# Row maxima of attention scores: one four-bank maximum per query tile in place of two double-buffered two-bank maxima

## The chip, the cores and the metric

One core of one Trainium2 chip. Times are device microseconds (us) of one execution of the whole program. The engines are TensorE (PE in the views; PEld is its weight load), VectorE (DVE), ScalarE (ACT), GpSimd (POOL) and SyncE (SP), which here issues the DMAs. Matmuls write to PSUM, which has eight banks of 512 float32 per partition; DVE and ACT read them there.

## The reference, cut to what matters

A pre-norm decoder layer: self-attention, then cross-attention to a context, then a mixture of experts, each added to x. The change lies in the cross-attention, whose softmax needs the maximum of every row of scores:

```python
scores = jnp.einsum('bhsr,bhlr->bhsl', q_r, k_r)   # 4 batches, 16 heads, 256 queries, 1601 keys
attn = jax.nn.softmax(scores, axis=-1)
ctx_c = jnp.einsum('bhsl,bld->bhsd', attn, kv_rope)
```

## The kernel before, in words

Four heads of one batch are a **group** (`C` = 1,024 query rows, eight tiles of 128: `QT` = 8); there are `G` = 16 groups, four for each batch. The 1,601 keys are `KT` = 13 key tiles of 128 (the last has 65).

**Two passes over the scores.** The first pass finds an approximate maximum for each query row, the second computes the scores transposed (keys on partitions), subtracts the maximum as one more row of the contraction, takes exponentials and multiplies by the values. The first pass runs one group ahead of the second, woven into it.

**First pass** (`max_chunk`, on PE L420 to L433, on DVE L1081 to L1086). A query tile against all keys is 128 x 1,608 scores: keys 0 to 803 (`SPLIT`) lie in the lower 64 rows of `kcat`, keys 804 to 1,607 in the upper 64, and a matmul takes `CW` = 402 of them. L430 uses the lower 64 rows of the array and L432 the upper 64, so the two run side by side and fill two banks. So a query tile is two **chunks** of two matmuls each, and a group has `NCHUNK` = 16. Even chunks go to banks 4 and 5, odd ones to banks 6 and 7, and PE waits on `s_mrd` for chunk c - 2 only (L426): it may fill one pair of banks while DVE reads the other. DVE reduces each chunk to a column of `mxp` (L1086); after the 16th `reduce_chunks` (L1088, semaphore `s_mx`) takes the larger of each two into `mx`, PE transposes `mx` (L437), `max_rows` (L1094) writes the negated row, and SP moves it by DMA into the query operand, for which `scores` of the next group waits (L387).

**The order of the main loop** is written out by hand. For each group g and key tile kt PE runs `scores(g, kt)` (L385, L388, four matmuls into banks 0 and 1), `context` of the key tile before (L400, bank 2), the chunks of group g + 1 that the table `CHUNKS` (L264) puts beside this key tile, at kt = 2 `add_up` of the group before (L444), and at kt = 5 and 8 of some groups four transposes of the next batch's keys (L372); the transposition of the maxima follows at kt = 11, and the projection of the queries of group g + 2 at kt = 12, into bank 6. DVE, which works strictly in the order of its program, has at each key tile: at kt = 4 the reciprocals of the group before (`reciprocal_sum`, L1121 and L1122), at kt = 6 and 9 of some groups the low part of the next keys (`key_low`, L1077), on even kt an addition of exponentials (`add_even`, L1111 and L1114), and then the chunks. ACT takes the exponentials (L760), POOL adds the odd key tiles (L992) and joins the two sums (L998).

**Group 0's maxima** come ahead of the main loop, in a list of jobs in which PE, ACT and DVE all follow the same order (`late`, L167). M.i is a chunk; the letters around it (D, E, A, W: products of weights; LT2: transposes of tokens; QP: projection of queries) are jobs of PE that ACT reads out. MX, MT and MR are the last steps of the maxima.

```python
264        CHUNKS = (0, 2, 1, 2, 1, 2, 1, 2, 2, 2, 1, 0, 0)
```

Of the kernel before, what the change touches and what calls it, by code (L numbers as in the profile page):

```python
# [21 lines left out]
B, S, D = 4, 256, 256  # L22
L, DC = 1601, 64
H, HK, DQ, R = 16, 128, 192, 64
E, I = 16, 176
P = 128
# [5 lines left out]
UNITS = 4  # L32
G = B * UNITS
C = 4 * S
QT = C // P
CW = 402
SPLIT = 2 * CW
NCHUNK = QT * 2
SHARED = 2 * I
NE = E * I // P  # L40
assert NE * P == E * I and NE % 2 == 0
# [9 lines left out]
def build(nc, x, ctxk, rope, wqkv, bqk, bvo, wout, wq, wkcq, wqr, wkr, wkckv, wo, gate, ffw, consts, out):  # L51
    f32, f32r = mybir.dt.float32, mybir.dt.float32r
    ACT, AX = mybir.ActivationFunctionType, mybir.AxisListType
    es = ExitStack()
    with es:
        def sb(name, shape, dt=f32):
            return es.enter_context(nc.sbuf_tensor(name, shape, dt))

        def sem(name):
            return es.enter_context(nc.semaphore(name))  # L60
# [48 lines left out]
        kcos = sb("kcos", [P, 2, KT, DC])  # L109
        kt2 = sb("kt2", [P, KT, DC])  # L110
        kvn = sb("kvn", [P, 2, KT, DC])
        mxp = sb("mxp", [P, QT, 2])
        mx = sb("mx", [P, QT])
        mrow = sb("mrow", [QT, 2, 2, P], f32r)
        arr = sb("arr", [P, 11264], f32r)
        Q1 = arr[:, 0:2048].rearrange("p (s n) -> p s n", s=2)
        Q2 = arr[:, 2048:4096].rearrange("p (s n) -> p s n", s=2)
        kcat = arr[:, 4096:7424].rearrange("p (s n) -> p s n", s=2)
# [22 lines left out]
        ps = es.enter_context(nc.psum_tensor("ps", [P, 8, 512], f32))  # L141
# [9 lines left out]
        for n in names:  # L151
# [13 lines left out]
                   QK.4 QK.5 N.0 T.0 QK.6 N.1 T.1 C.0 QK.7 C.1 V.2 O.0 S.2 O.1 N.2 S.3 V.3 N.3 T.2 E.0 D.4 T.3 C.2  # L165
                   K.0 E.1 C.3 D.5 K.1 O.2 D.6 K.2 O.3 LN2.0 D.7 E.2 K.3 E.3 A.0 LE2.0 A.1 D.8"""
        late = """D.9 LN2.1 D.10 LT2.0 LT2.1 LE2.1 A.2 QP.0 E.4 A.3 D.11 M.0 D.12 M.1 E.5 M.2 D.13 M.3 A.4 M.4 E.6 M.5 A.5  # L167
                  M.6 D.14 M.7 LT2.2 M.8 D.15 M.9 LT2.3 W.0 M.10 E.7 M.11 M.12 A.6 M.13 A.7 M.14 M.15 MX.0 W.1 W.2
                  MT.0 MR.0 QP.1 W.3"""
        early, late = ([(a, int(b)) for a, b in (w.split(".") for w in text.split())] for text in (early, late))  # L170
        jobs = early + late
        OTHER = ("LN1", "LN2", "LE1", "LE2", "QP", "M", "MX", "MT", "MR", "N")
        evac_by = {"LT1": "act", "QK": "act", "V": "dve", "S": "act", "T": "act", "C": "dve", "O": "dve", "D": "act",
                   "E": "act", "A": "act", "W": "act", "LT2": "act", "K": "dve"}
        bank_jobs = [j for j in jobs if j[0] not in OTHER]
# [34 lines left out]
        s_qlo = sem("s_qlo")  # L210
        s_mch = sem("s_mch")
        s_mrd = sem("s_mrd")
        s_mx = sem("s_mx")
        s_mt = sem("s_mt")
        s_mrow = sem("s_mrow")
        s_mq = sem("s_mq")
# [44 lines left out]
        GATE_BANK = {0: 4, 1: 4, 2: 6, 3: 6}  # L261
        N0 = 2 * NS
        PAIRS = NE // 2 - 1
        CHUNKS = (0, 2, 1, 2, 1, 2, 1, 2, 2, 2, 1, 0, 0)  # L264
        KPREP_AT = {(1, 5): 0, (1, 8): 1, (2, 5): 2, (2, 8): 3}
        assert sum(CHUNKS) == NCHUNK

# [95 lines left out]
        def _(pe):  # L363
            mm = nc.tensor.matmul
# [53 lines left out]
                last.then_inc(s_qp, 1)  # L418

            def max_chunk(g, i):  # L420
                c = NCHUNK * g + i
                if i == 0:
                    pe.wait_ge(s_qlo, 2 * g + 1)
                if i == 1:
                    pe.wait_ge(s_qlo, 2 * g + 2)
                if i >= 2 or g:  # L426
                    pe.wait_ge(s_mrd, c - 1)
                t, half = divmod(i, 2)
                b2, at = (g // UNITS) % 2, half * CW
                mm(ps[:, 4 + 2 * (c % 2), 0:CW], Q1[0:64, g % 2, t * P:(t + 1) * P],  # L430
                   kcat[0:64, b2, at:at + CW], start=True, stop=True)
                mm(ps[:, 5 + 2 * (c % 2), 0:CW], Q1[64:128, g % 2, t * P:(t + 1) * P],  # L432
                   kcat[64:128, b2, SPLIT + at:SPLIT + at + CW], start=True, stop=True).then_inc(s_mch, 1)  # L433

            def transpose_max(g):
                pe.wait_ge(s_mx, g + 1)
                nc.tensor.transpose(ps[0:QT, 3, 0:P], mx[:, :], ident[:, :]).then_inc(s_mt, 1)  # L437

            def add_up(g):
# [8 lines left out]
            for kind, i in jobs:  # L448
# [12 lines left out]
                if kind in ("LT1", "LT2"):  # L461

                    k, half = i % 2, i // 2
# [3 lines left out]
                    for t in range(4):  # L467
                        last = nc.tensor.transpose(ps[:, bk, t * P:(t + 1) * P], xn[:, half, t, k * P:(k + 1) * P], ident[:, :])
# [563 lines left out]
        def _(dve):  # L1032
# [48 lines left out]
            def max_chunk(g, i):  # L1081
                dve.wait_ge(s_mch, NCHUNK * g + i + 1)
                if i == 0 and g:
                    dve.wait_ge(s_mx, g)
                t, half = divmod(i, 2)
                V.reduce_max(mxp[:, t, half:half + 1], ps[:, 4 + 2 * half:6 + 2 * half, 0:CW], AX.XY).then_inc(s_mrd, 1)  # L1086

            def reduce_chunks(g):  # L1088
                dve.wait_ge(s_mrd, NCHUNK * (g + 1))
                if g:  # L1090
                    dve.wait_ge(s_mt, g)
                V.reduce_max(mx[:, :], mxp[:, :, :], AX.X).then_inc(s_mx, 1)

            def max_rows(g):  # L1094
                dve.wait_ge(s_mt, g + 1)
# [28 lines left out]
            for kind, i in jobs:  # L1124
                j = (kind, i)
                if kind == "LN1":
                    arrived(dve, f"x{i}")
                    layer_norm(i, i)
                elif kind == "LN2":
                    layer_norm(2 + i, i)  # L1130
                elif kind == "QP":
                    query_low(i)
                elif kind == "M":
                    max_chunk(0, i)
                elif kind == "MX":
                    reduce_chunks(0)
                elif kind == "MR":
                    max_rows(0)
                elif kind in ("MT", "LE1", "LE2"):
                    pass  # L1140
                elif kind == "S":
                    dve.wait_ge(s_bank, filled[j])
                    if i >= 2:
                        dve.wait_ge(s_probs, i - 1)
                    link(V.reduce_max(smx[:, i % 2, 0, :], ps[:, bank_of[j], :].rearrange("p (q k) -> p q k", q=2), AX.X))
                    V.tensor_scalar(smx[:, i % 2, 1, :], smx[:, i % 2, 0, :], -D ** -0.5, None, ALU.mult).then_inc(s_smax, 1)
                elif kind == "N":

                    evacuated(dve, ("S", i))
                    link(V.reciprocal(smx[:, i % 2, 3, :], smx[:, i % 2, 2, :]))  # L1150
                    for q in range(2):
                        ins = V.tensor_scalar(pr[:, i % 2, q, :], pr[:, i % 2, q, :], smx[:, i % 2, 3, q:q + 1], None, ALU.mult)
                    ins.then_inc(s_probs, 1)
                elif kind == "K":
                    dve.wait_ge(s_khi, KHI[i + 1])
                    for rows, lo, hi in key_parts(i):
                        ins = V.tensor_tensor(kcat[other(rows), 0, lo:hi], ps[0:64, bank_of[j], lo - 4 * P * i:hi - 4 * P * i],
                                              khs[0:64, 0, lo:hi].bitcast(f32), ALU.subtract)
                    ins.then_inc(s_evac["dve"], 1)
                elif evac_by[kind] == "dve":  # L1160
                    dve.wait_ge(s_bank, filled[j])
                    bk = ps[:, bank_of[j], :]
                    if kind == "V":
                        if i == 0:
                            dve.wait_ge(loads["bias"], 32)
                        ins = V.tensor_tensor(v_sb[:, 2 * i:2 * i + 2, :], bk.rearrange("p (t n) -> p t n", t=2),
                                              bvo_sb[:, 0:1, :].broadcast_to([P, 2, D]), ALU.add)
                    elif kind == "C":
                        if i >= 2:
                            dve.wait_ge(s_bank, filled[("O", i - 2)])  # L1170
                        ins = V.tensor_copy(cxT[:, i % 2, :, :], bk.rearrange("p (k n) -> p k n", k=2))
                    elif kind == "O":
                        xt = x_sb[:, 2 * i:2 * i + 2, :]
                        link(V.tensor_tensor(xt, xt, bk.rearrange("p (t n) -> p t n", t=2), ALU.add))
                        ins = V.tensor_tensor(xt, xt, bvo_sb[:, 1:2, :].broadcast_to([P, 2, D]), ALU.add)
                    ins.then_inc(s_evac["dve"], 1)
                    if kind == "O":
                        evacuated(dve, j)


            for g in range(G):
                for kt in range(KT):
                    if kt == 4 and g:
                        reciprocal_sum(g - 1)
                    if prepares_keys(g, kt - 1):
                        key_low(g // UNITS + 1, KPREP_AT[g % UNITS, kt - 1])
                    if kt % 2 == 0:
                        add_even(g, kt)
                    if g + 1 < G:
                        for i in chunks_beside(kt):  # L1190
                            max_chunk(g + 1, i)
                    if kt == 10 and g + 1 < G:
                        reduce_chunks(g + 1)
                    if kt == 11 and g + 1 < G:
                        max_rows(g + 1)
                    if kt == KT - 1 and g + 2 < G:
                        query_low(g + 2)
# [217 lines left out]
```

## Time and profile before

| | |
|---|---|
| median of 3 runs | 958.88 us (957.88 to 959.88) |
| profiled execution, its own time | 958.09 us |
| span of the profiled execution | 956.2 us |
| PE, DVE, ACT, POOL busy | 933.3, 617.8, 416.7, 328.3 us |
| granted TensorE clock, mean | 0.999 of full speed |
| prologue / main loop / experts | about 0 to 106, 106 to 677, 677 to 956 us |

A row of a timeline gives the start of an instruction in us from the start of the span, how long it lasted, engine, line, operation, output <- input by the program's names, shape and count; in brackets the idle time of the engine before it and what ended that. Instructions of one line that follow each other are merged into one row (x2, x5). PE's matmuls are pipelined, so their durations overlap; the time that a piece of work costs PE is read from one start to the next. In a row of a group of instructions "xcount | busy us, mean ns" is followed by the idle time of the engine ahead of them.

### The profile page before, as it was taken

To read this page: it belongs to the slowest core of one execution; us is meant where nothing else is said; L and a number is where in the kernel's file an instruction comes from. 1 tells how busy PE (TensorE), PEld (TensorE's weight loads), DVE (VectorE), ACT (ScalarE), POOL (GpSimd) and SP (SyncE) were. 2 spreads that over 40 slices of the span, in tenths; PEclk is the share of its full clock that TensorE was granted. 3 is DMA by queue.
4 is the path that set the end of the run, shared out by engine and by line. 5 is a ranking of instruction groups with operands and counts; after the bars stand their busy time and mean duration, and the time that the engine had idled before them with its cause. 6 is when DMAs were issued, how large, how long until landed. Compare 5 with 4: busy or idle time off the path is not lost.

```text
span 956.2 us, 12068 instructions
## 1 busy us (share of the span) xinstructions
PE 933.3 (98%) x4284; PEld 530.5 (55%) x4284; DVE 617.8 (65%) x820; ACT 416.7 (44%) x754; POOL 328.3 (34%) x160
## 2 busy tenths in 40 slices
PE   6999999999999999999999999999999999999997
PEld 3776544444443444443444444443678777777776
DVE  4357678788787787787887787783355444444444
ACT  3345444554544544545555445445235333333332
POOL 3200065353356344356353343345211111111120
PEclk9999999999999999999999999999999999999999
DMA  9120000000000000000000000000111111111111
GB/s 314 65 89 1 19 1 1 1 1 0 19 1 1 1 1 1 19 1 0 1 1 1 2 1 0 1 1 1 39 38 39 39 58 38 58 38 58 38 38 45
DMA packets 8877, 25.65 MB, mean 27 GB/s; under 512 B 1440, under 2 KB 1952, under 8 KB 8736
## 3 DMA queue, kind: packets, MB, share of 16 engines
q1 hardware_dynamic: 8832, 25.06, 8.0%
q8 instruction: 27, 0.44, 0.2%
q14 instruction: 18, 0.15, 0.1%
HBM read 23.87 MB, written 1.05 MB: 26 GB/s over the span
## 4 chain that ended last, share of the span: by engine, by line
PE 83%; DVE 8%; POOL 4%; issue 3%; ACT 1%; DMA 1%; DVEq 0%; SPq 0%; POOLq 0%; ACTq 0%
PE ps L400 17%; PE ps L630 14%; PE ps L385 11%; PE ps L654 8%; PE ps L388 8%; PE ps L430 7%; DVE mxp L1086 3%; PE ps L598 3%; PE ps L416 2%; PE ps L642 2%; DVE big L1114 2%; PE ps L444 2%; PE ps L522 2%; PE ps L476 1%; POOL big L992 1%
## 5 line engine op out<-in xcount | busy, mean ns | idle before, releaser
L760 ACT ACTIVATE big<-ps 128x512 f32<-128x512 f32 (+1 forms) x416 | 225.5, 594 | 251.7 <-PE ps L388 249.6
L1086 DVE TENSOR_REDUCE mxp<-ps 128x1 f32<-128x804 f32 x256 | 244.5, 989 | 64.4 <-PE ps L432 64.1
L400 PE MATMUL ps<-big,kvn 128*64 128x512 f32 (+1 forms) x832 | 224.2, 617 | 0.0
L992 POOL TENSOR_TENSOR big<-big 128x1024 f32<-128x1024 f32 x64 | 152.2, 2378 | 169.3 <-ACT big L760 169.3
L385 PE MATMUL ps<-arr 128*128 128x512 f32 (+1 forms) x416 | 185.0, 445 | 1.2 <-DVE arr L1068 1.0
L388 PE MATMUL ps<-arr 128*128 128x512 f32 (+1 forms) x416 | 164.2, 395 | 0.8 <-DMA arr<-mrow 0.8
L630 PE MATMUL ps<-arr 128*128 128x512 f32 x600 | 146.1, 392 | 0.3 <-issue 0.2
L1114 DVE TENSOR_TENSOR big<-big 128x1024 f32<-128x1024 f32 (+1 forms) x80 | 104.6, 1308 | 37.6 <-ACT big L760 34.8
L385 PEld LDWEIGHTS ps<-arr 128*128 128x128 f32 (+1 forms) x416 | 76.3, 183 | 85.1 <-issue 50.7
L630 PEld LDWEIGHTS ps<-arr 128*128 128x128 f32 x600 | 109.5, 188 | 21.6 <-issue 0.4
L1020 POOL TENSOR_TENSOR arr<-big,arr 128x768 fp32r<-128x768 f32 x25 | 45.9, 1836 | 203.2 <-ACT arr L874 203.2
L430 PEld LDWEIGHTS ps<-arr 64*128 64x128 f32 x256 | 42.2, 184 | 132.0 <-DVE mxp L1086 88.3
L989 POOL TENSOR_TENSOR big<-big 128x1024 f32<-128x1024 f32 x16 | 38.1, 2383 | 191.7 <-ACT big L760 191.7
L430 PE MATMUL ps<-arr 64*128 64x402 f32 x256 | 94.3, 416 | 2.4 <-DVE mxp L1086 1.3
L432 PE MATMUL ps<-arr 64*128 64x402 f32 x256 | 94.5, 417 | 0.0
L1238 DVE TENSOR_TENSOR big<-big,ps 128x512 f32<-128x512 f32 x46 | 31.6, 688 | 85.7 <-PE ps L630 85.7
L654 PE MATMUL ps<-arr 128*128 128x256 f32 x600 | 84.1, 289 | 1.7 <-DVE arr L1258 1.0
L400 PEld LDWEIGHTS ps<-big,kvn 128*64 128x64 f32 (+1 forms) x832 | 41.3, 134 | 75.6 <-issue 69.5
L388 PEld LDWEIGHTS ps<-arr 128*128 128x128 f32 (+1 forms) x416 | 76.7, 184 | 11.1 <-DMA arr<-mrow 1.1
L654 PEld LDWEIGHTS ps<-arr 128*128 128x128 f32 x600 | 74.4, 189 | 13.3 <-issue 11.9
L901 ACT ACTIVATE arr<-big 128x512 fp32r<-128x512 f32 x46 | 29.0, 631 | 105.5 <-DVE big L1246 102.1
L1258 DVE TENSOR_TENSOR arr<-big,arr 128x512 fp32r<-128x512 f32 x46 | 31.9, 692 | 32.2 <-ACT arr L901 31.4
(139 smaller groups left out, 860.7 us busy)
## 6 DMA issues: line engine op xcount, KB each, us to landing
big<-in_ffw SPq DMA_DIRECT2D x25, 448.0 KB, 3.3
big<-in_wq SPq DMA_DIRECT2D x4, 512.0 KB, 13.2
big<-in_wo SPq DMA_DIRECT2D x4, 512.0 KB, 5.4
kraw<-in_ctxk SPq DMA_DIRECT2D x4, 416.0 KB, 3.7
big<-in_wkcq SPq DMA_DIRECT2D x4, 384.0 KB, 12.4
x_sb<-in_x SPq DMA_DIRECT2D x2, 512.0 KB, 6.3
out<-x_sb SPq DMA_DIRECT2D x4, 256.0 KB, 2.1
kcos<-in_rope SPq DMA_DIRECT2D x1, 832.0 KB, 17.1
```

The lines of the kernel that those rows point to most:

```text
L385: mm(ps[0:m, half, :], kcat[:, b % 2, kt * P:kt * P + m], Q1[:, g % 2, cols], start=True, stop=False)
L388: mm(ps[0:m, half, :], khs[:, b % 2, kt * P:kt * P + m], Q2[:, g % 2, cols], start=False, stop=True).then_inc(s_sc, 1)
L400: last = mm(ps[64 * r:64 * r + 64, 2, :], kvn[0:m, (g // UNITS) % 2, kt, :], probs[0:m, n % 4, r * 512:r * 512 + 512], start=kt == 0, stop ...
L430: mm(ps[:, 4 + 2 * (c % 2), 0:CW], Q1[0:64, g % 2, t * P:(t + 1) * P], kcat[0:64, b2, at:at + CW], start=True, stop=True)
L432: mm(ps[:, 5 + 2 * (c % 2), 0:CW], Q1[64:128, g % 2, t * P:(t + 1) * P], kcat[64:128, b2, SPLIT + at:SPLIT + at + CW], start=True, stop=Tr ...
L630: last = mm(ps[:, bank, :], w[:, slot, at:at + P], a[:, k, tok], start=m == 0, stop=m == len(terms) - 1)
L654: last = mm(o, a[:, parity, t * P:(t + 1) * P], w[:, slot, at:at + D], start=first and m == 0 and tile % 2 == 0, stop=final and m == 2, sk ...
L760: acts(probs[0:m, n % 4, half * 512:half * 512 + 512], ps[0:m, half, :], ACT.Exp).then_inc(s_exp, 1)
L992: nc.gpsimd.tensor_tensor(accP, accP, probs[:, n % 4, :], ALU.add).then_inc(s_addP, 1)
L1020: nc.gpsimd.tensor_tensor(wlo[:, slot, 0:FW - P], wring[:, slot, 0:FW - P], whi[:, slot, 0:FW - P].bitcast(f32), ALU.subtract).then_inc(s_ ...
L1086: V.reduce_max(mxp[:, t, half:half + 1], ps[:, 4 + 2 * half:6 + 2 * half, 0:CW], AX.XY).then_inc(s_mrd, 1)
L1114: V.tensor_tensor(a[0:m], a[0:m], probs[0:m, n % 4, :], ALU.add).then_inc(s_addD, 1)
```

## The change

A query tile is now one piece: four matmuls fill banks 4 to 7, and one DVE instruction takes the maximum over the four banks, straight into `mx`. `NCHUNK` is 8, `mxp`, `reduce_chunks`, its job MX and `s_mx` are gone. PE waits for the read of the piece before (`s_mrd` of all earlier ones) ahead of each new one. The first piece of a group waits for all of `query_low`, where the first chunk waited for its first instruction only. The tables are redone: `CHUNKS` has one piece at kt = 1 to 7 and 9, `late` has M.0 to M.7.

```diff
-NCHUNK = QT * 2
+NCHUNK = QT
...
         late = """D.9 LN2.1 D.10 LT2.0 LT2.1 LE2.1 A.2 QP.0 E.4 A.3 D.11 M.0 D.12 M.1 E.5 M.2 D.13 M.3 A.4 M.4 E.6 M.5 A.5
-                  M.6 D.14 M.7 LT2.2 M.8 D.15 M.9 LT2.3 W.0 M.10 E.7 M.11 M.12 A.6 M.13 A.7 M.14 M.15 MX.0 W.1 W.2
-                  MT.0 MR.0 QP.1 W.3"""
+                  D.14 M.6 LT2.2 D.15 M.7 LT2.3 W.0 E.7 A.6 A.7 W.1 MT.0 W.2 MR.0 QP.1 W.3"""
...
-        CHUNKS = (0, 2, 1, 2, 1, 2, 1, 2, 2, 2, 1, 0, 0)
+        CHUNKS = (0, 1, 1, 1, 1, 1, 1, 1, 0, 1, 0, 0, 0)
...
             def max_chunk(g, i):
-                c = NCHUNK * g + i
                 if i == 0:
-                    pe.wait_ge(s_qlo, 2 * g + 1)
-                if i == 1:
                     pe.wait_ge(s_qlo, 2 * g + 2)
-                if i >= 2 or g:
-                    pe.wait_ge(s_mrd, c - 1)
-                t, half = divmod(i, 2)
-                b2, at = (g // UNITS) % 2, half * CW
-                mm(ps[:, 4 + 2 * (c % 2), 0:CW], Q1[0:64, g % 2, t * P:(t + 1) * P],
-                   kcat[0:64, b2, at:at + CW], start=True, stop=True)
-                mm(ps[:, 5 + 2 * (c % 2), 0:CW], Q1[64:128, g % 2, t * P:(t + 1) * P],
-                   kcat[64:128, b2, SPLIT + at:SPLIT + at + CW], start=True, stop=True).then_inc(s_mch, 1)
+                if i or g:
+                    pe.wait_ge(s_mrd, NCHUNK * g + i)
+                b2 = (g // UNITS) % 2
+                for half in range(2):
+                    at = half * CW
+                    mm(ps[:, 4 + half, 0:CW], Q1[0:64, g % 2, i * P:(i + 1) * P],
+                       kcat[0:64, b2, at:at + CW], start=True, stop=True)
+                    last = mm(ps[:, 6 + half, 0:CW], Q1[64:128, g % 2, i * P:(i + 1) * P],
+                              kcat[64:128, b2, SPLIT + at:SPLIT + at + CW], start=True, stop=True)
+                last.then_inc(s_mch, 1)
 
             def transpose_max(g):
-                pe.wait_ge(s_mx, g + 1)
+                pe.wait_ge(s_mrd, NCHUNK * (g + 1))
...
             def max_chunk(g, i):
                 dve.wait_ge(s_mch, NCHUNK * g + i + 1)
                 if i == 0 and g:
-                    dve.wait_ge(s_mx, g)
-                t, half = divmod(i, 2)
-                V.reduce_max(mxp[:, t, half:half + 1], ps[:, 4 + 2 * half:6 + 2 * half, 0:CW], AX.XY).then_inc(s_mrd, 1)
-
-            def reduce_chunks(g):
-                dve.wait_ge(s_mrd, NCHUNK * (g + 1))
-                if g:
                     dve.wait_ge(s_mt, g)
-                V.reduce_max(mx[:, :], mxp[:, :, :], AX.X).then_inc(s_mx, 1)
+                V.reduce_max(mx[:, i:i + 1], ps[:, 4:8, 0:CW], AX.XY).then_inc(s_mrd, 1)
...
-                    if kt == 10 and g + 1 < G:
-                        reduce_chunks(g + 1)
```

## Rows read from the trace of the kernel before

**Rows 1.** Page, part 1: busy time, share of the span, instructions.

```profile
PE 933.3 (98%) x4284; PEld 530.5 (55%) x4284; DVE 617.8 (65%) x820; ACT 416.7 (44%) x754; POOL 328.3 (34%) x160
```

**Rows 2.** Page, part 4: the chain that ended last, by engine.

```profile
PE 83%; DVE 8%; POOL 4%; issue 3%; ACT 1%; DMA 1%; DVEq 0%; SPq 0%; POOLq 0%; ACTq 0%
```

**Rows 3.** Timeline, PE, main loop, group 8: kt 3's chunks to the start of kt 6.

```profile
405.66 0.45 PE L430 MATMUL ps<-arr 64*128 64x402 f32 x1
...
405.96 0.34 PE L430 MATMUL ps<-arr 64*128 64x402 f32 x1
...
406.22 0.50 PE L385 MATMUL ps<-arr 128*128 128x512 f32 x1
...
408.36 0.45 PE L430 MATMUL ps<-arr 64*128 64x402 f32 x1
...
408.74 0.50 PE L385 MATMUL ps<-arr 128*128 128x512 f32 x1
...
410.88 0.44 PE L430 MATMUL ps<-arr 64*128 64x402 f32 x1
...
411.47 0.45 PE L430 MATMUL ps<-arr 64*128 64x402 f32 x1
...
411.85 0.50 PE L385 MATMUL ps<-arr 128*128 128x512 f32 x1
```

**Rows 4.** Groups of instructions by line and shape: the two PSUM maxima of DVE.

```profile
L1086 DVE TENSOR_REDUCE mxp<-ps 128x1 f32<-128x804 f32 x256 | 244.5, 989 | 64.4 <-PE ps L432 64.1
...
L1145 DVE TENSOR_REDUCE smx<-ps 128x2 f32<-128x512 f32 x4 | 2.8, 690 | 2.9 <-PE ps L490 2.9
```

**Rows 5.** Timeline, DVE and ACT, same stretch as rows 3.

```profile
406.16 1.90 DVE L1086 TENSOR_REDUCE mxp<-ps 128x1 f32<-128x804 f32 x2 [2.06 <-PE ps L432]
...
407.97 0.68 DVE L1121 TENSOR_TENSOR big<-big,ps 128x512 f32<-128x512 f32 x1
...
409.30 1.22 DVE L1114 TENSOR_TENSOR big<-big 128x1024 f32<-128x1024 f32 x1
...
410.43 2.83 DVE L1086 TENSOR_REDUCE mxp<-ps 128x1 f32<-128x804 f32 x3
...
412.70 1.09 ACT L760 ACTIVATE big<-ps 128x512 f32<-128x512 f32 x2 [2.02 <-PE ps L388]
```

**Rows 6.** Timeline, group 5, kt 6, where keys are prepared.

```profile
303.45 0.47 PE L385 MATMUL ps<-arr 128*128 128x512 f32 x1
...
305.81 1.23 DVE L1114 TENSOR_TENSOR big<-big 128x1024 f32<-128x1024 f32 x1 [0.28 <-ACT big L760]
...
306.95 0.99 DVE L1086 TENSOR_REDUCE mxp<-ps 128x1 f32<-128x804 f32 x1
```

**Rows 7.** Waits: who waited for whom, total us, times, longest.

```profile
PEld ps L444 <- POOL big L998: 3.2, 3, 1.1
```

**Rows 8.** Timeline, prologue, PE and DVE: group 0's maxima and what follows.

```profile
80.74 1.39 DVE L1070 TENSOR_TENSOR arr<-ps,arr 64x512 fp32r<-64x512 f32 x2
...
81.76 0.44 PE L430 MATMUL ps<-arr 64*128 64x402 f32 x1
...
82.14 1.10 PE L522 MATMUL ps<-big 128*96 128x256 f32 x4
...
83.18 0.44 PE L430 MATMUL ps<-arr 64*128 64x402 f32 x1
...
93.71 0.66 PE L468 MATMUL ps<-ident,xn 128*128 128x128 f32 x4
...
97.20 4.60 DVE L1086 TENSOR_REDUCE mxp<-ps 128x1 f32<-128x804 f32 x5 [0.40 <-PE ps L432]
...
100.06 0.45 PE L430 MATMUL ps<-arr 64*128 64x402 f32 x1 [0.27 <-DVE mxp L1086]
...
102.43 1.89 PE L416 MATMUL ps<-hT,A_sb 128*128 128x256 f32 x8
```

**Rows 9.** Windows: busy us of PE, PEld, DVE, ACT, POOL; granted clock, DMA.

```profile
82.00:102.00 20.00, 19.71 (x134) 12.48 (x134) 15.82 (x18) 7.75 (x16) 0.00 (x0) 1.00 0.00 1
```

**Rows 10.** Timeline, PE, the first matmuls of the kernel.

```profile
8.93 1.99 PE L522 MATMUL ps<-big 128*96 128x256 f32 x4 [8.93 <-DMA big<-in_wq]
```

More of the change, by code:

```diff
@@ L111, in build @@
         kvn = sb("kvn", [P, 2, KT, DC])
-        mxp = sb("mxp", [P, QT, 2])
         mx = sb("mx", [P, QT])
@@ L167, in build @@
         late = """D.9 LN2.1 D.10 LT2.0 LT2.1 LE2.1 A.2 QP.0 E.4 A.3 D.11 M.0 D.12 M.1 E.5 M.2 D.13 M.3 A.4 M.4 E.6 M.5 A.5
-                  M.6 D.14 M.7 LT2.2 M.8 D.15 M.9 LT2.3 W.0 M.10 E.7 M.11 M.12 A.6 M.13 A.7 M.14 M.15 MX.0 W.1 W.2
-                  MT.0 MR.0 QP.1 W.3"""
+                  D.14 M.6 LT2.2 D.15 M.7 LT2.3 W.0 E.7 A.6 A.7 W.1 MT.0 W.2 MR.0 QP.1 W.3"""
         early, late = ([(a, int(b)) for a, b in (w.split(".") for w in text.split())] for text in (early, late))
         jobs = early + late
-        OTHER = ("LN1", "LN2", "LE1", "LE2", "QP", "M", "MX", "MT", "MR", "N")
+        OTHER = ("LN1", "LN2", "LE1", "LE2", "QP", "M", "MT", "MR", "N")
         evac_by = {"LT1": "act", "QK": "act", "V": "dve", "S": "act", "T": "act", "C": "dve", "O": "dve", "D": "act",
@@ L212, in build @@
         s_mrd = sem("s_mrd")
-        s_mx = sem("s_mx")
         s_mt = sem("s_mt")
@@ L1134, in _ @@
                     max_chunk(0, i)
-                elif kind == "MX":
-                    reduce_chunks(0)
                 elif kind == "MR":
```

## The prediction, made before the changed kernel ran

> **What bounds the kernel now.** Read first the busy shares: PE is busy for 98% of the span, DVE for 65% [rows 1]. A busy matmul engine can still hide waits, as its ends are modelled, so next comes the chain that ended last: PE holds 83% of it, DVE 8% [rows 2]. The kernel is as long as PE's program, plus the places where PE waits for someone. Work taken from DVE is therefore worth nothing by itself; what counts is what a piece of the first pass costs PE, and whether PE has to wait for its bank.
>
> Both are read from the timeline of PE, from one start to the next, in group 8 [rows 3]. A main-loop step without chunks is scores and context: from the scores of kt 4 (406.22) to its chunk (408.36) is 2.14 us. One chunk alone adds 0.38 (408.36 to 408.74); two in one step add 0.56 together (405.66 to 406.22). So the second pair of matmuls, right behind the first, costs 0.18, not 0.38. At kt 5 the two chunks take 0.97 (410.88 to 411.85) instead of 0.56: the second one starts at 411.47, when DVE has read chunk 5. DVE was late because at kt 4 it has the two reciprocals and the addition ahead of that read [rows 5]. This wait, 0.41, stands in the groups 1 to 14.
>
> **What the four-bank read costs.** No row shows it. The two-bank one takes 0.989 for 804 elements, a one-bank maximum 0.690 for 512 [rows 4], so 292 more elements took 0.299, or 1.024 ns each. 804 more than the two-bank read make 0.989 + 0.823 = 1.81; two reads in a row take 1.90, and the rows of five (4.60) give 0.90 for each further one [rows 5, 8]. I take 1.82, nearest to the slope of the same operation. The ends: 1,608 elements at the slope alone, with no fixed part, 1.65; two isolated reads, 1.98. The Trainium skill, page "VectorE: DVE Perf Modes", section "The TRN2 errata — SBUF-src ops pay a fixed extra latency per instruction", gives a read out of PSUM a fixed part of 120 cycles and then an element per cycle at 0.96 GHz; that makes an estimate of 1.80 for this read (and 0.96 for the present one, which the row has at 0.989), by which the sum below would be 1 us lower.
>
> **The main loop, step by step.** PE's own work first, as every piece now has two pairs. Before, kt 2, 4, 6 and 10 had one chunk and kt 1, 3, 5, 7, 8, 9 two. Now kt 2, 4 and 6 cost 0.18 more each, kt 8 and 10 lose 0.56 and 0.38, the rest stay: 0.40 less for each group. The four matmuls are the same in number.
>
> Then the waits. A piece can start when the piece before it has been read. Its second pair starts 0.29 into the piece and lasts 0.34 (405.96), so the read may start 0.11 after the next step's start, and then takes 1.82: 1.93. PE wants the banks again 2.14 after that start. Scores and context cover the read, with 0.15 to spare after the 0.06 that passes from the end of a read to the matmul (410.43 + 0.98 = 411.41, to 411.47 [rows 3, 5]; 0.98 is one read of these three). So an odd kt is free where DVE is free. Two places are not:
>
> At kt 4, counted from its scores: the read of kt 3's piece ends at 1.93 and DVE can go on 0.09 before that, as 406.16 + 1.90 is 408.06 and the next instruction starts at 407.97 [rows 5]: 1.84. The reciprocals take 1.33 (407.97 to 409.30), the addition 1.13 (to 410.43). Kt 4's own read starts at 4.30 and ends at 6.12; PE gets the banks at 6.18. Without a wait the piece of kt 5 would start at 2.14 + 0.56 + 2.14 = 4.84. So PE waits 1.34, and kt 6 begins at 6.18 + 0.56 = 6.74 where it began at 5.63 before (406.22 to 411.85): 1.11 more, the old wait taken into account. Behind the waiting matmul stand all later scores; ACT and POOL are fed by these and only shift.
>
> At kt 6: exponentials end 1.94 after the scores' start (412.70 + 1.09 - 411.85 [rows 3, 5]), the addition runs from 1.97 to 3.10, kt 6's read to 4.92, PE at 4.98 against 4.84: a wait of 0.14 at kt 7. The same at kt 2 does no harm, since `add_up` stands between.
>
> A usual group: 0.18 (kt 2) + 1.11 (kt 4 and 5) + 0.18 (kt 6) + 0.14 (kt 7) - 0.56 - 0.38 = +0.67. That holds for eight groups (3, 4, 7, 8, 11 to 14): 5.4. In six (1, 2, 5, 6, 9, 10) keys are prepared: at kt 6 the addition starts at 2.36 (305.81 - 303.45) and the chunk's read at 3.50 (306.95) [rows 6], so the read ends at 5.32 and PE waits 5.38 - 4.84 = 0.54 at kt 7 instead of 0.14: +1.07 each, 6.4. In three of these (1, 5, 9) PE waits at kt 2 for POOL's sum anyway [rows 7], which hides the 0.18 there: -0.5. Group 0 has no reciprocals and no `add_up`: three waits of 0.14 at kt 3, 5 and 7 and three times 0.18, less 0.94: 0.0. Group 15 has no pieces. Main loop: **+11.3**.
>
> At nothing I cost the lost `reduce_chunks` and the transposition at kt 11: PE reaches it at the same point of the step, and kt 9's read ends during kt 10. SP's DMA of the maxima and the scores that wait for it thus keep their distance.
>
> **The prologue.** Here the cover between pieces is short. M.0 now waits for the end of `query_low` (80.74 + 1.39 = 82.13, so 82.2) instead of starting at 81.76. From then on a piece takes 0.67 to be filled (0.11 + 0.56), 1.82 to be read, 0.06 to be handed back: 2.55 at least from one M to the next, while the jobs between them are one of 1.04 (82.14 to 83.18) or less, or two with 1.8 at most, against the 1.99 that would hide it [rows 8]. So DVE sets the pace: M.7 at 82.2 + 7 x 2.55 = 100.05. After it come 0.56 and the jobs that stood between 93.71 and 102.43 in the trace, less their six chunks and the wait there: 8.72 - 6 x 0.38 - 0.27 = 6.17. QP.1 starts at 106.8 instead of 102.43: **+4.4**.
>
> **Sum**: 11.3 + 4.4 = 15.7, on the profiled execution's 958.09: 973.8. The median lies 0.79 above that execution, so I forecast **974.5**. The read's length carries the result: it stands seven times in the prologue, twice in each kt 4 of 14 groups (two reads stand in that line), once in each kt 7 and three times in group 0, 52 times in all. At 1.98 the sum is 8 us higher, 983; at 1.65 it is 9 lower, 966, as the small waits of kt 7 end at zero.
>
> **Rivals.** (A) *The larger read is cheap enough, and the kernel gets faster or stays.* The place is the wait at kt 5, the price the read. At 1.48 the sum is zero. At 1.14 no wait is left in the main loop (2 x 1.14 + 2.48 + 0.06 = 4.82); a usual group then loses 0.81, and the total is some 947. Against it: 1.48 would be 0.92 ns for each element with the fixed part in it, where the slope alone is 1.024 [rows 4]. For it: nobody has read four banks at once in this trace. The Trainium skill, page "Advanced Engine Details and Errata", section "The Read-Write Bubble", speaks for it: memory latency shows between instructions, not inside one, so large tiles pay it less often, and one instruction may read several banks. The rows agree as far as 0.989 alone against 0.90 in a row goes [rows 4, 8]. Faster 0.07, no change 0.06.
>
> (B) *The clock falls.* In the prologue PE would stop for about 1 us between nearly all pieces. The granted clock is 1.00 there in this trace, the 2.4 GHz level, with few waits [rows 9]. What a slow start costs, the kernel's first four matmuls show: after 8.93 us with nothing to do they took 1.99, where four of the same line take 1.10 at 82.14 [rows 8, 10], 1.8 times as much. Should PE run so through this stretch, its work there after the change (20.67 from M.0 to QP.1, less 0.27 and eight times 0.20, makes 18.8) would take 33.8 instead of the 24.6 forecast: 9 more, 984. The Trainium skill, page "TensorE: Matmul & The Clock Gate", section "A second HAM failure mode: psum-queue depth-cycling", describes such a kernel, with small idle times between groups that cycle through banks. Chance 0.04.
>
> (C) *The builder splits the four-bank maximum in two instructions*, so that the change does less than it says: 0.99 + 0.90 = 1.89 for a piece, 3.6 more, 978. It lies within the range, and the chance of slower holds it.
>
> **Numbers.** Forecast 0.83, A 0.13, B 0.04. The measurement tells about 0.2%, 2 us, from no change. Slower 0.87, no change 0.06, faster 0.07. The range takes the bounds of the read, and a little of A below: 963 to 983.
>
> **What would show it.** In the changed profile: 128 maxima of 128 x 1608 at about 1.82; steps of 2.70 at kt 1, 3 and 4; a piece that starts 3.5 after the scores of kt 5 instead of 2.14; M.0 to M.7 2.55 apart; QP.1 at 106.8 instead of 102.43; DVE's share of the chain well above 8%. A read under 1.5, a kt 5 whose piece starts without a wait, or a lower clock would prove me wrong.

## The result, and the profile after

The median of four runs went from 959.08 us to 979.60 us (978.22 to 979.99): the ratio is 1.0212, with a 95% interval from 1.0196 to 1.0229. Slower was forecast, at 974.5 with a range to 983; the loss is 20.5 us where the sum had 15.7. The profiled execution took 979.33 us, 977.5 of them in its span (956.2 before).

First the page of the changed kernel, busy times and the chain that ended last:

```profile
PE 932.5 (95%) x4284; PEld 530.1 (54%) x4284; DVE 604.6 (62%) x676; ACT 416.9 (43%) x754; POOL 328.4 (34%) x160
...
PE 74%; DVE 13%; issue 4%; POOL 4%; ACT 3%; DMA 1%; DVEq 0%; SPq 0%; ACTq 0%; POOLq 0%
```

DVE has 13 us less to do than before and a larger share of the chain, 13% for 8% [rows 1, 2]: less work, but more of it with PE waiting behind it. The same in the groups of instructions and in the waits:

```profile
L1081 DVE TENSOR_REDUCE mx<-ps 128x1 f32<-128x1608 f32 x128 | 234.3, 1830 | 94.5 <-PE ps L427 94.5
...
L425 PE MATMUL ps<-arr 64*128 64x402 f32 x256 | 82.8, 404 | 24.7 <-DVE mx L1081 23.4 <-DVE arr L1066 0.3
```

The four-bank read takes 1.83. Its matmuls (L425) stand 23.4 us idle for it.

Where the loss lies is read from two starts in the timeline of PE: the first `scores` of group 0, and those of the last key tile of group 15.

| | first scores | last key tile | between |
|---|---|---|---|
| before | 106.32 | 674.09 | 567.8 |
| after | 115.72 | 695.38 | 579.7 |

These are the rows, first of the kernel before, then of the changed one:

```profile
106.32 0.47 PE L385 MATMUL ps<-arr 128*128 128x512 f32 x1 [0.99 <-DVE arr L1068]
...
674.09 0.45 PE L385 MATMUL ps<-arr 128*65 128x512 f32 x1
```

```profile
115.72 0.47 PE L382 MATMUL ps<-arr 128*128 128x512 f32 x1 [0.99 <-DVE arr L1064]
...
695.38 0.45 PE L382 MATMUL ps<-arr 128*65 128x512 f32 x1
```

So 9.4 us were lost in the prologue and 11.9 in the main loop. This is the main loop, the timeline of group 8 around kt 4, to be held against [rows 3, 5]:

```profile
422.26 1.83 DVE L1081 TENSOR_REDUCE mx<-ps 128x1 f32<-128x1608 f32 x1 [1.60 <-PE ps L427]
...
424.01 0.68 DVE L1110 TENSOR_TENSOR big<-big,ps 128x512 f32<-128x512 f32 x1
...
424.86 0.50 PE L382 MATMUL ps<-arr 128*128 128x512 f32 x1
...
425.33 1.22 DVE L1103 TENSOR_TENSOR big<-big 128x1024 f32<-128x1024 f32 x1
...
426.46 1.82 DVE L1081 TENSOR_REDUCE mx<-ps 128x1 f32<-128x1608 f32 x1
...
428.34 0.45 PE L425 MATMUL ps<-arr 64*128 64x402 f32 x1 [1.28 <-DVE mx L1081]
...
430.87 1.23 DVE L1103 TENSOR_TENSOR big<-big 128x1024 f32<-128x1024 f32 x1
...
431.60 0.50 PE L382 MATMUL ps<-arr 128*128 128x512 f32 x1
...
432.01 1.83 DVE L1081 TENSOR_REDUCE mx<-ps 128x1 f32<-128x1608 f32 x1
...
433.89 0.45 PE L425 MATMUL ps<-arr 64*128 64x402 f32 x1
```

DVE reads kt 3's piece, then does the reciprocals and the addition, and only at 426.46 the piece of kt 4. Kt 5's scores start at 424.86 and its piece could at 427.00, 2.14 later; it starts at 428.34, 0.06 after that read. The same happens on a smaller scale at kt 6: its read ends at 433.84, and kt 7's piece, which could start at 433.74 (2.14 after its scores at 431.60), starts at 433.89, 0.15 late.

And the prologue, in windows of 4 us (the columns of [rows 9]; the granted clock is the third number from the end):

```profile
84.00:88.00 4.00, 2.45 (x16) 1.28 (x16) 2.42 (x2) 0.75 (x2) 0.00 (x0) 0.89 0.00 0
88.00:92.00 4.00, 4.00 (x16) 2.78 (x14) 2.58 (x2) 0.59 (x1) 0.00 (x0) 0.50 0.00 0
...
100.00:104.00 4.00, 4.00 (x14) 2.26 (x12) 1.83 (x1) 1.19 (x2) 0.00 (x0) 0.50 0.00 0
104.00:108.00 4.00, 3.42 (x26) 1.82 (x25) 1.83 (x1) 2.17 (x4) 0.00 (x0) 0.98 0.00 0
```

From 88 to 104 the granted clock is 0.50, the 1.2 GHz level. A busy PE (4.00 of 4.00) is no sign of speed there. The timeline of the same stretch:

```profile
82.08 0.45 PE L425 MATMUL ps<-arr 64*128 64x402 f32 x1 [0.35 <-DVE arr L1066]
...
84.64 0.45 PE L425 MATMUL ps<-arr 64*128 64x402 f32 x1 [0.90 <-DVE mx L1081]
...
87.20 0.70 PE L425 MATMUL ps<-arr 64*128 64x402 f32 x1 [0.91 <-DVE mx L1081]
...
88.17 2.02 PE L518 MATMUL ps<-big 128*96 128x256 f32 x4
...
90.18 0.70 PE L425 MATMUL ps<-arr 64*128 64x402 f32 x1
...
96.11 0.70 PE L425 MATMUL ps<-arr 64*128 64x402 f32 x1
...
100.63 0.70 PE L425 MATMUL ps<-arr 64*128 64x402 f32 x1
...
104.30 0.45 PE L425 MATMUL ps<-arr 64*128 64x402 f32 x1
...
107.99 1.57 PE L538 MATMUL ps<-big 64*128 64x64 f32 x16 [0.57 <-ACT big L840]
...
111.72 1.99 PE L413 MATMUL ps<-hT,A_sb 128*128 128x256 f32 x8
```

The first pieces stand 2.56 apart, with PE idle for 0.90 and 0.91 ahead of the second and third. Then the clock is at its lower level: four matmuls of L518 take 2.02 instead of 1.10 [rows 8], pieces with one job between them stand 2.97 apart (87.20 to 96.11 in three steps), and the first two with two jobs between them 4.52 (96.11 to 100.63).

### The profile page after: what moved, and what is told of

It is laid out like the page before. It is cut to its first block, busy times and chain, and to the rows that moved or that the text cites. A ratio compares the mean times of both kernels' runs of the same rounds, so it can differ in the third digit from the quotient of the medians.

```text
span 977.5 us, 11894 instructions
## 1 busy us (share of the span) xinstructions
PE 932.5 (95%) x4284; PEld 530.1 (54%) x4284; DVE 604.6 (62%) x676; ACT 416.9 (43%) x754; POOL 328.4 (34%) x160
## 4 chain that ended last, share of the span: by engine, by line
PE 74%; DVE 13%; issue 4%; POOL 4%; ACT 3%; DMA 1%; DVEq 0%; SPq 0%; ACTq 0%; POOLq 0%
PE ps L626 13%; PE ps L397 13%; PE ps L382 9%; PE ps L650 8%; PE ps L385 6%; DVE mx L1081 6%; PE ps L425 5%; DVE big L1103 4%; PE ps L594 3%; PE ps L413 2%; ACT big L756 2%; PE ps L638 2%; PE ps L440 2%; PE ps L518 2%; PE ps L472 1%
## 5 line engine op out<-in xcount | busy, mean ns | idle before, releaser
L1081 DVE TENSOR_REDUCE mx<-ps 128x1 f32<-128x1608 f32 x128 | 234.3, 1830 | 94.5 <-PE ps L427 94.5
L1103 DVE TENSOR_TENSOR big<-big 128x1024 f32<-128x1024 f32 (+1 forms) x80 | 101.9, 1273 | 28.7 <-ACT big L756 27.6
L425 PEld LDWEIGHTS ps<-arr 64*128 64x128 f32 x256 | 38.7, 189 | 128.7 <-DVE mx L1081 93.2
L425 PE MATMUL ps<-arr 64*128 64x402 f32 x256 | 82.8, 404 | 24.7 <-DVE mx L1081 23.4
L427 PE MATMUL ps<-arr 64*128 64x402 f32 x256 | 82.9, 404 | 0.0
L385 PEld LDWEIGHTS ps<-arr 128*128 128x128 f32 (+1 forms) x416 | 76.7, 184 | 11.3 <-DMA arr<-mrow 1.1
L650 PEld LDWEIGHTS ps<-arr 128*128 128x128 f32 x600 | 74.4, 189 | 13.3 <-issue 11.9
```

What stands on the lines that cost most here:

```text
L385: mm(ps[0:m, half, :], khs[:, b % 2, kt * P:kt * P + m], Q2[:, g % 2, cols], start=False, stop=True).then_inc(s_sc, 1)
L425: mm(ps[:, 4 + half, 0:CW], Q1[0:64, g % 2, i * P:(i + 1) * P], kcat[0:64, b2, at:at + CW], start=True, stop=True)
L427: last = mm(ps[:, 6 + half, 0:CW], Q1[64:128, g % 2, i * P:(i + 1) * P], kcat[64:128, b2, SPLIT + at:SPLIT + at + CW], start=True, stop=True)
L650: last = mm(o, a[:, parity, t * P:(t + 1) * P], w[:, slot, at:at + D], start=first and m == 0 and tile % 2 == 0, stop=final and m == 2, sk ...
L1081: V.reduce_max(mx[:, i:i + 1], ps[:, 4:8, 0:CW], AX.XY).then_inc(s_mrd, 1)
L1103: V.tensor_tensor(a[0:m], a[0:m], probs[0:m, n % 4, :], ALU.add).then_inc(s_addD, 1)
```

## The experiments

Two theories to be told apart. **T1**: all of the loss is PE waiting for the read of the piece before, at places that can be named (kt 5 and kt 7, and the prologue), and the clock adds to it in the prologue only. **T2**: the loss is spread, as DVE is too late throughout, or four banks are handed over at once; then moving a piece or a job only moves the wait. Each edit is against the changed kernel, unless it says otherwise; `...` marks lines left out. Each ratio is to the kernel before, measured again beside the experiment: 958.77 for `e1` to `e4`, 959.10 for `e5` to `e8`.

**The old prologue with the new main loop** (`e1`).

```diff
...
+            def first_chunk(c):
+                if c < 2:
+                    pe.wait_ge(s_qlo, c + 1)
+                else:
+                    pe.wait_ge(s_mrd, c - 1)
...
             def max_chunk(g, i):
+                if g == 0:
+                    first_chunk(i)
+                    return
...
-                  D.14 M.6 LT2.2 D.15 M.7 LT2.3 W.0 E.7 A.6 A.7 W.1 MT.0 W.2 MR.0 QP.1 W.3"""
+                  M.6 D.14 M.7 LT2.2 M.8 D.15 M.9 LT2.3 W.0 M.10 E.7 M.11 M.12 A.6 M.13 A.7 M.14 M.15 MX.0 W.1 W.2
+                  MT.0 MR.0 QP.1 W.3"""
```

> Group 0's maxima in the prologue are made as before the change (16 chunks, two pairs of banks in turn, the old list of jobs); the main loop is the changed one. Theory (the main loop cost 11.9 us through waits of 1.35 at kt 5, 0.15 to 0.7 at kt 7; the prologue cost the other 9.4): the first scores start near 106.3 again instead of 115.7, the granted clock is 1.00 throughout, and the time is 959.1 + 11.9 = 971. Rival (the prologue's loss is made in the main loop's first groups or belongs to the program as a whole): 976 to 980.

Measured: 970.71 against 958.77, ratio 1.0126 (1.0106 to 1.0146). First scores at 106.48, last key tile at 686.10: 579.6 between, the changed kernel's main loop to a tenth. The window of the prologue has the clock at 1.00:

```profile
82.00:102.00 20.00, 19.70 (x134) 12.49 (x136) 15.81 (x18) 7.71 (x16) 0.00 (x0) 1.00 0.00 1
```

So the two losses are separate and add up.

**Work in the gaps of the prologue** (`e2`). Twenty matmuls whose result nobody reads.

```diff
                 elif kind == "M":
+                    if 1 <= i <= 5:
+                        for n in range(4):
+                            mm(ps[:, 3, :], kcat[:, 0, 0:P], Q1[:, 0, 0:512], start=True, stop=True)
                     max_chunk(0, i)
```

> Four matmuls of 128x512 that nobody reads, into bank 3, ahead of the pieces M.1 to M.5 of the prologue, where TensorE waited 0.9 us for VectorE: 20 matmuls more work, some 0.93 us in each gap. Theory (the prologue lost 4.4 us to waits for the reads and 4.3 more because the clock fell to 0.5 from 87 to 104 after the first waits): the clock stays at 1.00, the pieces start 2.55 to 2.6 apart, M.7 near 100.1 to 100.5 instead of 104.3, and the time is 975. Rival 1 (the fall of the clock was not on the path, the pieces were far apart for another reason): 979.6, no change. Rival 2 (added TensorE work is simply added): 984.

Measured: 975.73, ratio 1.0171 (1.0155 to 1.0188), 3.9 less than the changed kernel's median, with more work. Window, and the timeline of PE with the first added matmuls (L452) and the first and last piece:

```profile
82.00:102.00 20.00, 19.11 (x110) 12.02 (x109) 13.85 (x10) 5.15 (x11) 0.00 (x0) 1.00 0.00 0
```

```profile
83.02 0.45 PE L425 MATMUL ps<-arr 64*128 64x402 f32 x1 [0.35 <-DVE arr L1069]
...
84.34 1.28 PE L452 MATMUL ps<-arr 128*128 128x512 f32 x4
...
101.26 0.45 PE L425 MATMUL ps<-arr 64*128 64x402 f32 x1 [0.48 <-DVE mx L1084]
```

The clock stays at 1.00, and M.0 to M.7 take 18.24, where they took 22.22. Rival 1 (no change) and rival 2 (work adds up) both fall: the lower clock was on the path, and it came from the gaps.

**The same jobs, spread between the pieces** (`e3`).

```diff
-        late = """D.9 LN2.1 D.10 LT2.0 LT2.1 LE2.1 A.2 QP.0 E.4 A.3 D.11 M.0 D.12 M.1 E.5 M.2 D.13 M.3 A.4 M.4 E.6 M.5 A.5
-                  D.14 M.6 LT2.2 D.15 M.7 LT2.3 W.0 E.7 A.6 A.7 W.1 MT.0 W.2 MR.0 QP.1 W.3"""
+        late = """D.9 LN2.1 D.10 LT2.0 LT2.1 LE2.1 A.2 QP.0 E.4 A.3 D.11 M.0 D.12 E.5 M.1 D.13 LT2.2 M.2 E.6 A.4 M.3 D.14 A.5
+                  M.4 D.15 LT2.3 M.5 W.0 E.7 M.6 W.1 A.6 M.7 A.7 W.2 W.3 MT.0 MR.0 QP.1"""
```

> The changed kernel with the same jobs of the prologue in another order: two jobs between any two pieces (1.6 to 2.05 us of TensorE) in place of one or two, and fewer left for the end. Theory (the gaps cost the time, and the clock falls because of them): waits of 0.5 at most between pieces, the clock at 1.00, M.7 near 100.1 with only 2.7 us of jobs behind it, first scores at 105.4 to 106.5 instead of 115.7, time 970. Rival (the clock falls with short waits too): first scores near 110, time 974 to 976. Rival (the four-bank reads themselves cost the prologue its time, whatever the order): 978 or more.

Measured: 970.37, ratio 1.0119 (1.0100 to 1.0137); the time is as expected. The clock is 1.00 from 82 to 102, though two waits of 0.46 are left. From M.0 (82.05) to M.7 (100.05) 18.00 pass. The window:

```profile
82.00:102.00 20.00, 18.98 (x134) 12.51 (x136) 14.10 (x8) 7.55 (x16) 0.00 (x0) 1.00 0.00 1
```

First scores start at 104.98, 0.4 before the range expected and 1.3 earlier than before the change, but their second matmul then waits as long for the DMA of the maxima, as the timeline shows:

```profile
104.98 0.58 PE L382 MATMUL ps<-arr 128*128 128x512 f32 x1
...
106.91 0.50 PE L385 MATMUL ps<-arr 128*128 128x512 f32 x1 [1.34 <-DMA arr<-mrow]
```

**No piece at kt 4** (`e4`).

```diff
-        CHUNKS = (0, 1, 1, 1, 1, 1, 1, 1, 0, 1, 0, 0, 0)
+        CHUNKS = (0, 1, 1, 1, 0, 1, 1, 1, 1, 1, 0, 0, 0)
```

> The changed kernel with CHUNKS (0,1,1,1,0,1,1,1,1,1,0,0,0): the piece of kt 4, which was read behind the two reciprocals and the addition, moves to kt 8. Theory (that read is what TensorE waits 1.35 for at kt 5 of 14 groups): the wait at kt 5 goes, one of 0.15 comes at kt 9 of 15 groups, 14 x 1.35 - 15 x 0.15 = 16.7 less, 963. Rival (VectorE is short of time over the whole step sequence, so the wait only moves to kt 6 or 7): 975 to 980.

Measured: 970.18, ratio 1.0111 (1.0090 to 1.0132). The main loop is 570.2 (116.09 to 686.29), 9.5 shorter where 16.7 was expected. The wait at kt 5 is gone, but in the usual groups kt 7 now waits 1.06 instead of 0.15. The timeline of group 3 around kt 6:

```profile
241.10 1.27 POOL L999 TENSOR_TENSOR big<-big 128x512 f32<-128x512 f32 x1
...
241.32 2.13 DVE L1103 TENSOR_TENSOR big<-big 128x1024 f32<-128x1024 f32 x1
...
243.38 1.82 DVE L1081 TENSOR_REDUCE mx<-ps 128x1 f32<-128x1608 f32 x1
...
245.26 0.45 PE L425 MATMUL ps<-arr 64*128 64x402 f32 x1 [0.99 <-DVE mx L1081]
```

The addition took 2.13 instead of 1.22, beside POOL's product `norm` (L999), and the read stood behind it. Neither expectation was right: the wait at kt 5 went without a new one at kt 6, but 8 x 0.9 were given back at kt 7, behind a longer addition. That the product made it longer is so far only argued; `e8` tries it.

**The same, with POOL's product later** (`e8`).

```diff
-        CHUNKS = (0, 1, 1, 1, 1, 1, 1, 1, 0, 1, 0, 0, 0)
+        CHUNKS = (0, 1, 1, 1, 0, 1, 1, 1, 1, 1, 0, 0, 0)
...
-                    if kt == 5 and g:
+                    if kt == 9 and g:
                         norm(g - 1)
```

> As e4, with GpSimd's product of the group before (norm) behind the odd addition of kt 9 instead of kt 5. In e4 the wait at kt 5 went, but one of 1.06 came at kt 7 of the eight usual groups, where the addition of kt 6 took 2.13 instead of 1.22 beside that product. Theory (the two engines slow each other): the addition takes 1.22 at kt 6, the wait at kt 7 is 0.15 again, 8 x 0.9 = 7 less than e4, 963. Rival (the addition was long for its place in VectorE's order, not for GpSimd): 970 as e4.

Measured: 962.33, ratio 1.0034 (1.0023 to 1.0045). In the profile its first scores stand 2.4 earlier than those of `e4`, but this is not the edit's doing: M.0 already starts 2.6 earlier (81.24 against 83.85), for a reason that stays open. The main loop alone, 562.7 (113.66 to 676.32), is 7.5 shorter than that of `e4`. Timeline, the addition of kt 6 and the read behind it, then POOL's next work:

```profile
238.85 1.23 DVE L1103 TENSOR_TENSOR big<-big 128x1024 f32<-128x1024 f32 x1
240.00 1.83 DVE L1081 TENSOR_REDUCE mx<-ps 128x1 f32<-128x1608 f32 x1
241.60 2.40 POOL L988 TENSOR_TENSOR big<-big 128x1024 f32<-128x1024 f32 x1 [2.94 <-ACT big L756]
```

With POOL idle the addition takes 1.23. That settles what `e4` gave back; the time is as expected, and the rival falls.

**Half a read** (`e7`). The maximum leaves out the upper half of the keys; every matmul stays.

```diff
-                V.reduce_max(mx[:, i:i + 1], ps[:, 4:8, 0:CW], AX.XY).then_inc(s_mrd, 1)
+                V.reduce_max(mx[:, i:i + 1], ps[:, 4:6, 0:CW], AX.XY).then_inc(s_mrd, 1)
```

> The changed kernel with a read of banks 4 and 5 only: the maximum leaves out the upper half of the keys, all matmuls and their order stay. The read is 0.99 instead of 1.83. Theory (52 reads on the path, and no wait left under 1.14): no wait over 0.1 for a read in prologue or main loop, clock at 1.00, scores of group 0 near 105 to 106, 946 to 948. Rival (TensorE waits because four banks must be handed over at once, however long the read): 965 or more.

Measured: 948.84, ratio 0.9887 (0.9872 to 0.9903). First scores at 106.56, main loop 556.5, 11.2 shorter than before the change. The groups of instructions have the read:

```profile
L1081 DVE TENSOR_REDUCE mx<-ps 128x1 f32<-128x804 f32 x128 | 127.0, 992 | 110.8 <-PE ps L427 110.8
```

That is 0.8 above the upper end expected. The largest wait for a read is one of 0.26 in the prologue, where 0.1 was expected at most, and kt 7 of eight groups still starts 0.11 to 0.12 late. The rival falls: four banks are still handed over at once; what costs the time is the length of the read.

**A table that avoids both bad places** (`e5`). The prologue of `e3`, with W.3 between MR.0 and QP.1.

```diff
...
-        CHUNKS = (0, 1, 1, 1, 1, 1, 1, 1, 0, 1, 0, 0, 0)
+        CHUNKS = (0, 1, 1, 1, 0, 1, 0, 1, 1, 1, 1, 0, 0)
```

> The changed kernel with the prologue's jobs spread between the pieces (as in e3, with W.3 moved behind the transposition of the maxima) and CHUNKS (0,1,1,1,0,1,0,1,1,1,1,0,0): no piece at kt 4, where VectorE has the reciprocals, and none at kt 6, where the addition of exponentials took 2.13 in e4 beside GpSimd's product. Theory (every loss is a read that TensorE waits for at a known place): waits of 0.15 at kt 9 and at the transposition, 0.35 more at kt 10 in six groups, none at kt 5 and 7; the prologue as long as before the change; 953 to 955, faster than the kernel before. Rival (VectorE's lateness again moves on to the next piece): 959 or more.

Measured: 953.02 against 959.10, ratio 0.9928 (0.9914 to 0.9942): as expected, and faster than both kernels. First scores at 106.22, main loop 562.3. The waits at kt 5 and 7 are gone; one of 0.11 to 0.15 is left at kt 9 in most groups, and the transposition of the maxima waits 0.16 to 0.54, more than the 0.15 expected there. The read is unchanged:

```profile
L1081 DVE TENSOR_REDUCE mx<-ps 128x1 f32<-128x1608 f32 x128 | 234.3, 1830 | 79.4 <-PE ps L427 79.2
```

**The kernel before, in that table** (`e6`), double-buffered; the edit is against the kernel before.

```diff
-        CHUNKS = (0, 2, 1, 2, 1, 2, 1, 2, 2, 2, 1, 0, 0)
+        CHUNKS = (0, 2, 2, 2, 0, 2, 0, 2, 2, 2, 2, 0, 0)
```

> The kernel before, with its two pairs of banks in turn and its 16 chunks, in the main-loop table of e5: CHUNKS (0,2,2,2,0,2,0,2,2,2,2,0,0), prologue untouched. It tells the table from the four-bank read. If what e5 gains is the table's (two pairs in one step cost 0.56 instead of 2 x 0.38, and the old wait of 0.41 at kt 5 goes), this is as fast as e5, 951 to 954. If the single large read is what gains, this stays at 957 to 959.

Measured: 955.35, ratio 0.9952 (0.9938 to 0.9966); main loop 563.1. It lies 1.4 above the upper end of the first expectation, yet well below the second: most of the gain is the table's. Of the 5.5 by which `e5`'s main loop is shorter than that of before, the table alone brings 4.7; by the medians of whole runs it brings 3.8 of 6.1. What holds it back stands in the waits, PE's transposition of the maxima behind `reduce_chunks`:

```profile
PE ps L437 <- DVE mx L1092: 7.8, 15, 0.7
```

## Why the prediction was right, and where it missed

**The read.** Taken as 1.82, measured 1.83; that the two-bank read's slope goes on over four banks carried nearly all of the forecast. Rival A fell with it, as it needed 1.48 for no loss: two reads in a row would take 0.99 + 0.90 = 1.89, so the merge saves DVE 0.06 for each tile. That the time hangs on the read's length is shown by `e7`: with 0.99 the kernel takes 948.8, where the prediction had 947 for a read that nobody waits for.

**The main loop** was forecast at +11.3 and measured at +11.9, wait by wait: PE's piece at kt 5 starts 1.34 late (forecast 1.34), kt 7 waits 0.15 to 0.16 (0.14), and in the groups that prepare keys 0.56 to 0.57 (groups 1, 5, 9) or 0.69 to 0.70 (groups 2, 6, 10), where 0.54 was taken from group 5 for all six. The mechanism at kt 5, two reads with reciprocals and addition between them, is shown by `e4`, where that wait went.

**The prologue** is the step that missed: +4.4 forecast, +9.4 measured. The waits were there as described, 0.90 and 0.91 and pieces 2.56 apart, but the text said that DVE sets the pace down to M.7 at 100.05, with the clock at its full level. M.7 started at 104.30. From M.0 to M.7 22.22 passed instead of 17.85, 4.4 more, as the clock was at 0.50 for most of it. `e2`, in which the gaps hold other matmuls, took 18.24 there with the clock at 1.00, and `e3`, which got the clock back by order alone, 18.00: so some 4 of the 4.4 are the clock's. Another 0.57 is a small cover that I had costed at nothing: before, pieces stood between E.7 and A.6, and without them A.6 waits for ACT to read E.7 out (107.99).

The fall of the clock stood there as rival B, with a chance of 0.04 and a price of 9. The chance was far too low: all three kernels with this prologue and a full read had it (the changed one, `e4` and `e8`), in each of their 15 executions, whose mean clock is 0.991 to 0.995; no execution of the others lies below 0.997. The price was too high, because I took the whole stretch 1.8 times, while jobs between the pieces that take 1.8 times as long first fill the waits: 2.97 from piece to piece instead of 2.56. The clock was also back before QP.1 (0.98 in the window from 104 on). The Trainium skill, page "TensorE: Matmul & The Clock Gate", section "A second HAM failure mode: psum-queue depth-cycling", names small idle times between groups of matmuls that cycle through PSUM banks as something that takes the clock down and up again. The trace agrees, with idle times of 0.90 and 0.91 ahead of one fall to 0.50. I gave weight to rows of a stretch in which PE hardly waited, and these could not speak about one in which it waits between every two jobs.

So by the prediction's own list of signs, in which a lower clock stands, one of its steps is wrong, and that 979.6 lies inside the range is in part luck: the part above 974.5 stood for a longer read, up to 1.98, but the read was 1.83 and the clock filled that part.

**Rival C** fell: 128 reads of 1,608 elements stand in the profile.

## What to carry to other kernels

Merging two double-buffered steps into one large step helps the engine that is not the bound and exposes its whole latency to the one that is; so work out for each place in the schedule whether the work between two handovers covers the larger read, and move the pieces away from the places where it does not, as `e5` did, 0.7% below the kernel before with the same read. Most of that gain is the table's and not the merge's: `e6`, with two-bank reads, lies 0.5% below the kernel before. Where a change puts idle times of about 1 us between several short bursts of matmuls in a row, as in this prologue, reckon with the lower clock for that stretch; the single waits of 1.28 to 1.31 in 14 groups of `e1` left its mean clock at 0.998 to 1.000. And before moving an operation into a freed slot, look at what the engine next to it does at that time.

## What the runs showed of the hardware that was not expected

**More work, less time.** Twenty matmuls that nobody reads made the changed kernel 3.9 us faster (`e2`), by keeping the granted clock at 1.00. How many gaps it takes is not fixed: with the same prologue the clock was 0.50 from the window at 88 on in the changed kernel, but 1.00 up to 92 in `e4`, whose mean clock from 92 to 96 was 0.71. The fall came after two waits of 0.90 and 0.91 in the first (by M.2 at 87.20) and after four of 0.89 to 1.10 in `e4` (by M.4 at 94.11). What decides this moment was not tried.

**VectorE's addition beside GpSimd's product.** In `e4` the addition started at 241.32, the product ran until 242.37, and the addition ended at 243.45: that is 1.08 from the product's end, a little less than its usual 1.22, as if it had stood still until then. In `e8`, where the product comes later, the addition of kt 10 is the long one, and it ends 1.07 after the product (249.48 + 1.29 = 250.77, to 251.84):

```profile
249.48 1.29 POOL L999 TENSOR_TENSOR big<-big 128x512 f32<-128x512 f32 x1
...
249.96 1.88 DVE L1103 TENSOR_TENSOR big<-big 128x1024 f32<-128x1024 f32 x1
```

The Trainium skill, page "SBUF — State Buffer", section "SBUF: two separate sides", says that a VectorE operation with two SBUF inputs and a GpSimd operation that reads SBUF take a shared pair of ports for a whole instruction each, and the later one waits. The trace agrees with that for this pair: beside the product the addition took 2.13 (`e4`, kt 6) and 1.88 (`e8`, kt 10), with POOL idle 1.23.
